# Attention on 32-row and 32-column tiles of TensorE's array, denominators turned to one row per query, layernorms over eight blocks at once

## The chip, the core and the metric

The kernel runs on one core of a Trainium2 chip. The metric is the device time of one execution in microseconds; the kernel before takes 4223.79 us (median of 3 runs, 4223.62 to 4225.08). The engines are named as in the profile: PE (TensorE matmuls), PEld (its weight loads), DVE (VectorE), ACT (ScalarE), POOL (GpSimd) and SP (the queue that issues most DMAs).

## The reference

32 sequences of 512 tokens, width 64, all in float32:

```python
h = W[x] + positions                                       # (32, 512, 64)
h = h + attention(layernorm(h))                            # windows of 128, shifted by 64, 8 heads of 8
h = h + experts(layernorm(h))                              # 4 experts, gates from a graph attention
# attention, for each window: q, k, v = split(xw @ qkv_weight.T + qkv_bias)
attn = softmax(q @ k.T * 8 ** -0.5 + bias_table[rel] + mask)
out = (attn @ v) @ proj_weight.T + proj_bias
# gates: graph of 16384 nodes with 262144 edges (sorted by dst in the kernel) and a loop on each node
e = leaky_relu(a_src[src] + a_dst[dst], 0.2)
agg = segment_sum(h_gat[src] * segment_softmax(e, dst), dst)
w, i = top_2(mean_over_heads(layernorm(agg)));  out = sum_e gate_e * (gelu(x @ W1[e] + b1[e]) @ W2[e] + b2[e])
```

## The kernel before, in words

There are 128 blocks, each one attention window of 128 tokens (tokens on the partitions). The program has no scheduler: each engine's instructions stand in the order in which its own function issues them, and semaphores (named in `S[...]`) join the engines. Four stages follow one another:

1. The edges are sorted on DVE, in part with transposes on PE (L897, L904), while POOL gathers the embeddings (L293).
2. The attention loop. Each engine has a function `attend(n)` that is called for n = -2 to 128; pass n works on several blocks at once: PE scores block n+1 while it turns the probabilities of block n and projects block n-1. In DVE's instruction stream, `second_level` follows the passes 28 to 31, `third_level` 58 and 59, and `addresses` 61 (L2_STEP, L3_STEP, ADDR_STEP): these search the sorted edges for each node's first edge and use rows that POOL gathers during the loop (L299, L302). After `addresses` POOL scatters a row per block (L308).
3. The expert stage: 32 chunks, each gated by 64 gathers on POOL (L316).
4. The end: gather of each node's last edge, gates, mixing, stores.

In the loop one block takes these steps. The layernorm of the block (DVE L563, its statistics by BN instructions L599, L609, its inverse root spread over passes) is transposed (PE L918) and copied (ACT L834). PE makes q and k stacked in one product (L936) and v in another (L937). DVE spreads k over eight heads: L590 multiplies 64 rows of k, repeated 8 times, by `hmask`, so that head h has zeros in all rows but its own eight. PE then makes the scores of four heads in each of two products over all 128 rows (L925). DVE adds the bias and takes the least value per query (L582, eight instructions), ACT exponentiates (L823, eight), PE transposes the eight 128x128 probability tiles (L930), ACT copies them out of PSUM in two halves (L838), and PE multiplies with v (L959). `v_mat` of a head is 128 columns wide, with v in the columns of its own head and ones in the head's columns of the upper half, so that one accumulation over eight heads leaves outputs in rows 0 to 63 and denominators, eight equal rows per head, in rows 64 to 127 of `bank_o`. DVE inverts these 64x128 denominators (L568), multiplies (L573), PE projects (L949), DVE adds to the residual (L606) and takes the statistics of the second layernorm (L612, L613); L555, L947, L850, L953 and L571 make the row of each block that the graph part uses.

All products are in float32. The profile shows each matmul as two weight loads and two passes, a transpose as one of each.

## Time and profile before

| | |
|---|---|
| median of 3 runs | 4223.79 us |
| the profiled execution | 4222.61 us, its span 4220.5 us |
| PE busy | 1299.9 us (31%) |
| DVE busy | 1878.0 us (44%) |
| ACT busy | 788.9 us (19%) |
| POOL busy | 2606.3 us (62%) |
| mean granted TensorE clock | 0.591 of 2.4 GHz |

The span is the time from the first to the last instruction; the profiled execution's time lies 2.1 us above its span and 1.2 us below the median. The busy shares are means over stages with different limits, so each stage is to be read by itself. The granted clock is given in the profile as a share of 2.4 GHz and has two levels here, 0.50 (1.2 GHz) and 1.00.

### The profile page before, as it was taken

What the parts mean: (1) busy time and instruction counts of PE and PEld (TensorE: products, weight loads), DVE (VectorE), ACT (ScalarE), POOL (GpSimd) and SP (SyncE); (2) the same over time, 40 slices, a digit from 0 to 9 for tenths busy, and PEclk for the clock granted to TensorE, in tenths of its full rate; (3) what the DMA queues carried; (4) which work ended last, traced back from release to release, by engine and by line L of the source; (5) the groups of instructions that cost most, each with busy time, mean ns of one, the idle gap of its engine ahead of it and who ended that gap; (6) DMA issues with size and microseconds to landing.
All of it is one profiled execution on the core that took longest, in us unless ns stands there. A gap on an engine that the chain in (4) does not pass through costs nothing.

```text
span 4220.5 us, 25819 instructions
## 1 busy us (share of the span) xinstructions
PE 1299.9 (31%) x6519; PEld 962.1 (23%) x6519; DVE 1878.0 (44%) x6337; ACT 788.9 (19%) x2135; POOL 2606.3 (62%) x2695
## 2 busy tenths in 40 slices
PE   0022069989998111211221121121121121121000
PEld 0011057767886000110110110110010010010000
DVE  8999999989996111211211211111121121121188
ACT  0011057667775000100100000000010010010000
POOL 5630065555112777777777777777777777777571
PEclk6555589999998555555555555555555555555555
DMA  2000033000000111111111111111111111111133
GB/s 92 16 12 0 10 21 21 11 15 7 4 4 5 26 24 24 37 24 24 26 35 24 24 37 24 24 37 24 24 38 24 24 37 24 24 37 23 39 96 95
DMA packets 168424, 117.61 MB, mean 28 GB/s; under 512 B 82432, under 2 KB 159029, under 8 KB 167381
## 3 DMA queue, kind: packets, MB, share of 16 engines
q0 software_dynamic: 86112, 37.70, 7.6%
q1 hardware_dynamic: 82165, 78.27, 5.8%
q8 instruction: 53, 0.87, 0.1%
q14 instruction: 94, 0.77, 0.1%
HBM read 62.46 MB, written 53.33 MB: 27 GB/s over the span
## 4 chain that ended last, share of the span: by engine, by line
POOL 47%; DVE 24%; issue 17%; PE 10%; DMA 1%; SPq 1%; ACT 0%; DVEq 0%; POOLq 0%
POOL room L316 46%; DVE room L377 5%; DVE room L378 5%; PE bank L959 3%; PE four L925 3%; DVE attn_room L582 2%; DVE late L590 2%; PE four L930 1%; DVE rden L568 1%; POOL late L329 1%; DMA room<-expert_out 1%; DVE room L794 1%; PE bank L953 0%; DVE room L463 0%; DVE cnt_f L464 0%
## 5 line engine op out<-in xcount | busy, mean ns | idle before, releaser
L316 POOL DMA_INDIRECT room<-node_rows,src_i x2048 | 1940.0, 947 | 624.1 <-issue 624.1
L665 DVE TENSOR_TENSOR lg<-room 128x256 f32<-128x256 f32 x32 | 13.6, 425 | 2107.4 <-DMA room<-node_rows,src_i 2107.4
L983 PE MATMUL bank<-xT,w_sb 65*128 65x512 f32 x256 | 230.2, 1081 | 2007.6 <-ACT xT L860 2007.6
L983 PEld LDWEIGHTS bank<-xT,w_sb 65*128 65x128 f32 x256 | 78.3, 321 | 2123.7 <-ACT xT L860 2022.1
L865 ACT ACTIVATE four<-ex 128x256 f32<-128x256 f32 x32 | 12.4, 388 | 2261.4 <-DVE ex L679 2261.4
L823 ACT ACTIVATE attn_room<-attn_room,nmin 128x128 f32<-128x128 f32 x1024 | 324.6, 393 | 35.7 <-DVE nmin L582 34.4
L308 POOL DMA_INDIRECT a_tab<-rows_sb,addr_i x128 | 123.3, 964 | 321.8 <-DVE rows_sb L571 238.3
L299 POOL DMA_INDIRECT room<-smp_tab,p_i x128 | 121.3, 947 | 318.5 <-DVEq L468 275.9
L959 PE MATMUL bank<-prT,late 128*128 128x128 f32 x2048 | 268.5, 286 | 0.0
L925 PE MATMUL four<-late,qT 128*128 128x512 f32 x512 | 249.1, 610 | 3.5 <-DVE late L590 2.9
L959 PEld LDWEIGHTS bank<-prT,late 128*128 128x128 f32 x2048 | 244.7, 196 | 3.9
L990 PEld LDWEIGHTS four<-w_sb,attn_room 128*128 128x128 f32 x1024 | 220.9, 332 | 89.2 <-ACT attn_room L863 89.2
L990 PE MATMUL four<-w_sb,attn_room 128*128 128x64 f32 x1024 | 226.0, 422 | 39.7 <-DVE eo L697 38.4
L293 POOL DMA_INDIRECT h_sb<-in_emb,tok_i x128 | 166.8, 1303 | 105.6 <-DMA h_sb<-in_emb,tok_i 55.9
L377 DVE TENSOR_TENSOR room<-room 128x512 f32<-128x512 f32 (+1 forms) x269 | 225.2, 837 | 11.4 <-ACT room L817 0.8
L582 DVE CUSTOM_DVE_ANT_0 attn_room<-rb_sb,four 128x128 f32<-128x128 f32 x1024 | 221.7, 274 | 5.2 <-PE four L925 5.0
L378 DVE TENSOR_TENSOR room<-room 128x512 f32<-128x512 f32 (+1 forms) x269 | 222.9, 829 | 0.0
L302 POOL DMA_INDIRECT room<-dst_tab,s_i x128 | 121.0, 946 | 92.5 <-DVE s_i L479 51.0
L838 ACT ACTIVATE prT<-four 128x512 f32<-128x512 f32 x256 | 139.1, 595 | 170.2 <-PE four L930 170.1
L590 DVE TENSOR_TENSOR late<-bank,hmask 64x1024 f32<-64x1024 f32 x128 | 154.7, 1209 | 2.0 <-PE bank L937 1.9
L329 POOL DMA_INDIRECT late<-scan_rows,end_i x128 | 130.8, 1022 | 40.1 <-issue 38.7
L930 PEld LDWEIGHTS four<-cst,attn_room 128*128 128x128 f32 x1024 | 120.8, 142 | 67.9 <-issue 67.3
(254 smaller groups left out, 2496.5 us busy)
## 6 DMA issues: line engine op xcount, KB each, us to landing
room<-node_rows,src_i POOLq DMA_INDIRECT x2048
scan_rows<-room SPq DMA_DIRECT2D x32, 768.0 KB, 4.9
expert_out<-eo SPq DMA_DIRECT2D x32, 512.0 KB, 3.0
room<-expert_out SPq DMA_DIRECT2D x16, 1024.0 KB, 5.8
a_tab<-xn_all SPq DMA_DIRECT2D x4, 1024.0 KB, 7.4
room<-a_tab SPq DMA_DIRECT2D x32, 128.0 KB
out<-h_sb SPq DMA_DIRECT2D x12, 256.0 KB, 5.9
room<-in_edges SPq DMA_DIRECT2D x2, 1024.0 KB, 5.9
```

The source lines that it names most:

```text
L293: gp.indirect_dma_start(h_sb[:, s * WIN + w, :], None, emb, bass.IndirectOffsetOnAxis(ap=tok_i[:, w, s:s + 1], axis=0)).then_inc(S["emb_ga ...
L316: gp.indirect_dma_start(nodes[:, c % 2, j, :], None, node_rows, bass.IndirectOffsetOnAxis(ap=src_i[:, c * C + j:c * C + j + 1], axis=0)).t ...
L329: gp.indirect_dma_start(end_rows[:, g % 2, b, :], None, scan_rows, bass.IndirectOffsetOnAxis(ap=end_i[:, g * GRP + b:g * GRP + b + 1], axi ...
L377: v.tensor_tensor(dst[0], src[0], src[1], ALU.min)
L378: return v.tensor_tensor(dst[1], src[0], src[1], ALU.max)
L582: last = v.tensor_tensor_reduce(out=ss[:, h, :], in0=rb_sb[:, mask, h, :], in1=s_ps[half][:, (h % 4) * P:(h % 4 + 1) * P], scale=1.0, scal ...
L590: v.tensor_tensor(km[0:D, :, :], bank_q[0:D, 0:P].rearrange("p (a k) -> p a k", a=1).to_broadcast([D, NH, P]), hmask[:, :].rearrange("p (h ...
L823: last = a.activation(pr[:, h, :], ss[:, h, :], ACT.Exp, bias=nmin[:, h:h + 1], scale=-1.0)
L925: t.matmul(s_ps[half], qT[:, :], km[:, 4 * half:4 * half + 4, :], start=True, stop=True).then_inc(S["s_mm"], 1)
L959: last = t.matmul(bank_o[:, 0:P], v_mat[n % 2][:, h, :], prT[:, h, :], start=h == 0, stop=h == NH - 1)
L983: t.matmul(hid_ps[e % 2][:, :], w1_sb[:, e, :], xT2[:, :, :], start=True, stop=True).then_inc(S["hid_mm"], 1)
L990: last = t.matmul(p_ps[e // 2][:, col:col + D], hh[:, e, k * P:(k + 1) * P], w2_sb[:, e, :], start=True, stop=True)
```

## The change

Scores: q and k get a place in 128 rows, heads i and i+4 in the 32-row strip i. k is copied twice under a mask (kx, 128x256), and four products of 32 rows each, one per strip, make two heads' scores each (L987). Output: v of a head stands in 32 columns (8 columns v, one of ones) and each head's product writes 32 rows of PSUM, heads h and h+4 the same ones (L1027). Denominators: the raw output is copied (L637), a product with a selecting matrix turns the denominators to one row per query (L1020), DVE inverts 128x12 numbers (L653), spreads them (L656), PE transposes them back (L1031) and DVE multiplies (L619) one pass later. Layernorms: sums, centering, squares and scaling run over eight blocks in one instruction, in slots of the passes that `norms(n, k)` picks. The projection comes a pass later, rows for the graph part go in pairs, and the loop has one more pass (n = -2 to 129). The bank in which probabilities are transposed has room for one half, so `turn` and `turned` alternate with other work. `second_level`, `third_level` and `addresses` are moved to passes 37, 79 and 82.

```diff
-        hmask = sb("hmask", [D, NH])
-        qkvw_sb = sb("qkvw_sb", [P, 3 * D])
+        qkvw_sb = sb("qkvw_sb", [P, 2 * P + D])
...
+        qx = sb("qx", [P, P])
+        kx = sb("kx", [P, 2, P])
+        late = sb("late", [P, 2560])
+        v_room = [late[:, k * 272:(k + 1) * 272].rearrange("p (g x) -> p g x", g=2) for k in range(3)]
+        v_put = [room_k[:, :, 0:P].rearrange("p g (i c) -> p g i c", c=32)[:, :, :, 0:HD] for room_k in v_room]
+        v_tile = [late[:, k * 272:k * 272 + 2 * P].rearrange("p (h c) -> p h c", c=32) for k in range(3)]
...
+        score = [quarter[h % 4][:, h // 4 * P:(h // 4 + 1) * P] for h in range(NH)]
         s_ps, p_ps = quarter[0:2], quarter[2:4]
...
-        L2_STEP, L3_STEP, ADDR_STEP = 28, 58, 60
+        L2_STEP, L3_STEP, ADDR_STEP = 37, 79, 81
...
+            def ln_root(part):
+                if part == 0:
+                    return v.tensor_scalar(ln_var[:, :], ln_var[:, :], 1.0 / D, EPS, ALU.mult, ALU.add)
+                return root_op(part, ln_y[:, :], ln_var[:, :], ln_t[:, :])
+            def ln_mean(k, o):
+                return v.tensor_reduce(ln_sum[:, k * OCT:(k + 1) * OCT], oct_of(h_sb, o), AX.X, ALU.add)
+            def ln_center(k, o):
+                return v.scalar_tensor_tensor(oct_of(xn_all, o), over_d(ln_sum[:, k * OCT:(k + 1) * OCT]), -1.0 / D, oct_of(h_sb, o), ALU.mult, ALU.add)
+            def ln_square(o):
+                return v.tensor_tensor(sq, oct_of(xn_all, o), oct_of(xn_all, o), ALU.mult)
+            def ln_spread(k):
+                return v.tensor_reduce(ln_var[:, k * OCT:(k + 1) * OCT], sq, AX.X, ALU.add)
+            def ln_apply(k, o):
+                return v.tensor_tensor(oct_of(xn_all, o), oct_of(xn_all, o), over_d(ln_y[:, k * OCT:(k + 1) * OCT]), ALU.mult)
+            def norms(n, k):
+                r, o1, o2 = n % OCT, n // OCT + 2, n // OCT - 1
...
+                elif (r, k) == (2, 1) and gone:
+                    dve.wait_ge(S["resid_done"], (o2 + 1) * OCT)
+                    after("mean2", ln_mean(1, o2))
...
             def attend(n):
...
-                    inverse = do.mark(v.reciprocal(rden[:, :], bank_o[D:P, 0:P]))
...
+                if 0 <= n - 2 < NB:
+                    dve.wait_ge(S["rdT_mm"], n - 1)
+                    dve.wait_ge(S["raw_ready"], n - 1)
+                    v.tensor_tensor(oT[:, :], o_raw, bank_y[:, 0:P], ALU.mult).then_inc(S["oT_ready"], 1)
+                norms(n, 0)
                 if 0 <= n + 1 < NB:
                     mask = (n + 1) % WIN // (WIN - 1)
+                    dve.wait_ge(S["s_mm"], n + 2)
                     for half in range(2):
-                        dve.wait_ge(S["s_mm"], 2 * (n + 1) + half + 1)
                         if n >= 0:
                             dve.wait_ge(S["probs"], 2 * n + half + 1)
                         for h in range(4 * half, 4 * half + 4):
-                            last = v.tensor_tensor_reduce(out=ss[:, h, :], in0=rb_sb[:, mask, h, :], in1=s_ps[half][:, (h % 4) * P:(h % 4 + 1) * P], scale=1.0,
+                            last = v.tensor_tensor_reduce(out=ss[:, h, :], in0=rb_sb[:, mask, h, :], in1=score[h], scale=1.0,
                                                           scalar=3.0e38, op0=ALU.add, op1=ALU.min, accum_out=nmin[:, h:h + 1])
                         last.then_inc(S["nmin_ready"], 1)
...
+                        if half == 0:
+                            norms(n, 1)
+                if 0 <= n - 1 < NB:
+                    dve.wait_ge(S["o_mm"], n)
+                    if n > 1:
+                        dve.wait_ge(S["oT_ready"], n - 1)
+                    v.tensor_copy(o_raw, bank_o[:, 0:P]).then_inc(S["raw_ready"], 1)
+                norms(n, 2)
+                if 0 <= n - 2 < NB:
+                    dve.wait_ge(S["proj_mm"], n - 1)
+                    v.tensor_tensor(h_sb[:, n - 2, :], h_sb[:, n - 2, :], bank_y[:, P:P + D], ALU.add).then_inc(S["resid_done"], 1)
+                m = n - LAST - 1
+                if m >= 0 and m % 2 == 0 and m < NB - LAST:
+                    dve.wait_ge(S["gat_mm"], m + 2)
+                    v.tensor_copy(rows_sb[:, m:m + 2, :], bank_y[:, 448:448 + 2 * ROW].rearrange("p (w f) -> p w f", f=ROW)).then_inc(S["rows_ready"], 2)
+                norms(n, 3)
                 if n + 2 < NB:
...
-                    v.tensor_tensor(km[0:D, :, :], bank_q[0:D, 0:P].rearrange("p (a k) -> p a k", a=1).to_broadcast([D, NH, P]),
-                                    hmask[:, :].rearrange("p (h a) -> p h a", a=1).to_broadcast([D, NH, P]), ALU.mult).then_inc(S["km_ready"], 1)
...
-                    do(v.bn_stats(stat[:, 1, (n - 1) % LN, :], h_sb[:, n - 1, :]))
...
+                    dve.wait_ge(S["kqv_mm"], n + 3)
+                    v.tensor_tensor(kx[:, :, :], bank_x[:, 0:P].rearrange("p (a k) -> p a k", a=1).to_broadcast([P, 2, P]),
+                                    wide(head_mask).to_broadcast([P, 2, P]), ALU.mult).then_inc(S["k_ready"], 1)
+                if 0 <= n - 1 < NB:
+                    dve.wait_ge(S["den_mm"], n)
+                    do(v.reciprocal(rd8, bank_y[:, 496:496 + SEL]))
+                norms(n, 4)
+                if 0 <= n - 1 < NB:
+                    v.tensor_copy(rdx.rearrange("p (i c) -> p i c", c=32)[:, :, 0:3 * HD].rearrange("p i (g d) -> p i g d", d=HD),
+                                  rd8.rearrange("p (g i a) -> p i g a", g=3, a=1).to_broadcast([P, 4, 3, HD])).then_inc(S["rdx_ready"], 1)
...
+            def turned(n, half):
+                act.wait_ge(S["pT_mm"], 2 * n + half + 1)
+                a.activation(prT[:, 4 * half:4 * half + 4, :], bank_t[:, :].rearrange("p (h k) -> p h k", h=4), ACT.Copy).then_inc(S["pT_ready"], 1)
             def attend(n):
...
-                    a.activation(v_wide[(n + 1) % 2][:, :, 0:HD], bank_q[:, P:P + D].rearrange("p (h d) -> p h d", h=NH), ACT.Copy).then_inc(S["v_ready"], 1)
                 if n + 2 < NB:
                     act.wait_ge(S["xT_mm"], n + 3)
...
+                    a.activation(xT[0:D, :], bank_x[0:D, 320:320 + P], ACT.Copy).then_inc(S["xT_ready"], 1)
                 if 0 <= n < NB:
...
-                        a.activation(prT[:, 4 * half:4 * half + 4, :], p_ps[half].rearrange("p (h k) -> p h k", h=4), ACT.Copy).then_inc(S["pT_ready"], 1)
+                    if n:
+                        act.wait_ge(S["o_mm"], n)
+                    turned(n, 0)
                 if 0 <= n + 1 < NB:
                     exps(n + 1, 0)
...
-                    a.activation(qT[0:D, :], bank_q[D:P, 0:P], ACT.Copy).then_inc(S["q_ready"], 1)
+                if 0 <= n < NB:
+                    turned(n, 1)
                 if 0 <= n + 1 < NB:
                     exps(n + 1, 1)
...
+                if n + 2 < NB:
+                    act.wait_ge(S["k_ready"], n + 3)
+                    if n >= -1:
+                        act.wait_ge(S["s_mm"], n + 2)
+                    a.activation(qx[:, :], bank_x[:, P:2 * P], ACT.Copy).then_inc(S["q_ready"], 1)
+                    a.activation(v_put[(n + 2) % 3], bank_x[:, 2 * P:2 * P + D].rearrange("p (g i d) -> p g i d", g=2, d=HD), ACT.Copy).then_inc(S["v_ready"], 1)
+                m = n - LAST
+                if m >= 0 and m % 2 == 0 and m < NB - LAST:
+                    act.wait_ge(S["xT2_mm"], m + 2)
+                    act.wait_ge(S["resid_done"], n - 1)
+                    a.activation(xT2[0:D, m % WIN:m % WIN + 2, :], bank_y[0:D, 192:192 + 2 * P].rearrange("p (w k) -> p w k", k=P), ACT.Copy).then_inc(S["xT2_ready"], 2)
...
+            def turn(n, half):
+                pe.wait_ge(S["probs"], 2 * n + half + 1)
+                if n or half:
+                    pe.wait_ge(S["pT_ready"], 2 * n + half)
+                for h in range(4 * half, 4 * half + 4):
+                    last = t.transpose(bank_t[:, (h % 4) * P:(h % 4 + 1) * P], pr[:, h, :], ident)
+                last.then_inc(S["pT_mm"], 1)
             def attend(n):
                 if n + 2 < NB:
...
+                    pe.wait_ge(S["xn_ready"], ((n + 2) // OCT + 1) * OCT)
+                    if n > -2:
+                        pe.wait_ge(S["v_ready"], n + 2)
+                    t.transpose(bank_x[0:D, 320:320 + P], xn_all[:, n + 2, :], ident).then_inc(S["xT_mm"], 1)
                 if 0 <= n + 1 < NB:
...
+                    pe.wait_ge(S["k_ready"], n + 2)
                     pe.wait_ge(S["q_ready"], n + 2)
                     if n >= 0:
                         pe.wait_ge(S["nmin_ready"], 2 * n + 2)
...
-                        t.matmul(s_ps[half], qT[:, :], km[:, 4 * half:4 * half + 4, :], start=True, stop=True).then_inc(S["s_mm"], 1)
+                    for i in range(4):
+                        rows = slice(32 * i, 32 * i + 32)
+                        last = t.matmul(quarter[i][:, 0:2 * P], qx[rows, :], kx[rows, :, :], start=True, stop=True)
+                    last.then_inc(S["s_mm"], 1)
                 if 0 <= n < NB:
...
+                    turn(n, 0)
+                m = n - LAST
+                if 0 <= n - 2 < NB:
+                    pe.wait_ge(S["oT_ready"], n - 1)
+                if m >= 0 and m % 2 == 0 and m < NB - LAST:
+                    pe.wait_ge(S["xn2_ready"], m // OCT * OCT + OCT)
+                    for k in range(2):
+                        t.transpose(bank_y[0:D, 192 + k * P:192 + (k + 1) * P], xn_all[:, m + k, :], ident).then_inc(S["xT2_mm"], 1)
+                m -= 1
+                if m >= 0 and m % 2 == 0 and m < NB - LAST:
+                    pe.wait_ge(S["xT2_ready"], m + 2)
+                    for k in range(2):
+                        t.matmul(bank_y[:, 448 + k * ROW:448 + (k + 1) * ROW], xT2[0:D, m % WIN + k, :], wg_sb[:, :], start=True, stop=True).then_inc(S["gat_mm"], 1)
+                if 0 <= n - 2 < NB:
+                    t.matmul(bank_y[:, P:P + D], oT[:, :], projw_sb[:, :], start=True, stop=True).then_inc(S["proj_mm"], 1)
                 if n + 2 < NB:
                     pe.wait_ge(S["xT_ready"], n + 3)
...
-                    t.matmul(bank_q[:, 0:P], qkvw_sb[:, 0:P], xT[:, :], start=True, stop=True)
-                    t.matmul(bank_q[:, P:P + D], xT[:, :], qkvw_sb[:, P:P + D], start=True, stop=True).then_inc(S["kq_mm"], 1)
...
+                    for k in range(2):
+                        t.matmul(bank_x[:, k * P:(k + 1) * P], qkvw_sb[:, k * P:(k + 1) * P], xT[:, :], start=True, stop=True)
+                    t.matmul(bank_x[:, 2 * P:2 * P + D], xT[:, :], qkvw_sb[:, 2 * P:2 * P + D], start=True, stop=True).then_inc(S["kqv_mm"], 1)
+                if 0 <= n < NB:
+                    turn(n, 1)
+                if 0 <= n - 1 < NB:
+                    pe.wait_ge(S["raw_ready"], n)
                     if n > 1:
                         pe.wait_ge(S["resid_done"], n - 1)
...
+                    if m >= 0 and m < NB - LAST:
+                        pe.wait_ge(S["rows_ready"], m // 2 * 2 + (0 if m % 2 else 2))
+                    if m + 1 >= 0 and m + 1 < NB - LAST:
+                        pe.wait_ge(S["xT2_ready"], (m + 1) // 2 * 2 + 2)
+                    t.matmul(bank_y[:, 496:496 + SEL], o_raw, den_sel, start=True, stop=True).then_inc(S["den_mm"], 1)
                 if 0 <= n < NB:
                     pe.wait_ge(S["v_ready"], n + 1)
                     for h in range(NH):
                         if h % 4 == 0:
                             pe.wait_ge(S["pT_ready"], 2 * n + h // 4 + 1)
-                        last = t.matmul(bank_o[:, 0:P], v_mat[n % 2][:, h, :], prT[:, h, :], start=h == 0, stop=h == NH - 1)
+                        part = slice(32 * (h % 4), 32 * (h % 4) + 32)
+                        last = t.matmul(bank_o[part, 0:P], v_tile[n % 3][:, h, :], prT[:, h, :], start=h < 4, stop=h >= 4)
                     last.then_inc(S["o_mm"], 1)
...
+                if 0 <= n - 1 < NB:
+                    pe.wait_ge(S["rdx_ready"], n)
+                    t.transpose(bank_y[:, 0:P], rdx, ident).then_inc(S["rdT_mm"], 1)
```

PE, one pass in the middle of the loop, before (`late` is v_mat in L959 and km in L925, `cst` the identity in a transpose):

```order
L918 MATMUL bank<-cst,xn 64x128
L925 MATMUL four<-late,qT 128x512 x2
L930 MATMUL four<-cst,attn_room 128x128 x8
L936 MATMUL bank<-xT,qkvw_sb 128x128
L937 MATMUL bank<-qkvw_sb,xT 128x64
L947 MATMUL bank<-cst,xn_all 64x128
L949 MATMUL bank<-projw_sb,oT 128x64
L953 MATMUL bank<-wg_sb,xT 128x24
L959 MATMUL bank<-prT,late 128x128 x8
```

and after, an odd pass (an even one has L997, two transposes, in the place of L1002; `late` is v_tile in L1027, o_raw in L1020, rdx in L1031):

```order
L979 MATMUL bank6<-cst,xn_all 64x128
L987 MATMUL four<-kx,qx 128x256 x4
L971 MATMUL bank0<-cst,attn_room 128x128 x4
L1002 MATMUL bank7<-wg_sb,xT2 128x24 x2
L1004 MATMUL bank7<-projw_sb,oT 128x64
L1008 MATMUL bank6<-xT,qkvw_sb 128x128 x2
L1009 MATMUL bank6<-qkvw_sb,xT 128x64
L971 MATMUL bank0<-cst,attn_room 128x128 x4
L1020 MATMUL bank7<-cst,late 128x12
L1027 MATMUL bank1<-prT,late 32x128 x8
L1031 MATMUL bank7<-cst,late 128x128
```

The two score products of 512 columns became four of 256, the v products write 32 rows each instead of 128, L1020 and L1031 are new, there is one product more in front of v (L1008), and the transposes of probabilities stand in two halves.

ACT, the same place, before (the probabilities' copies together, qT between the two halves of the exponentials):

```order
L831 ACTIVATE late<-bank 128x8x8
L834 ACTIVATE xT<-bank 64x128
L838 ACTIVATE prT<-four 128x512 x2
L823 ACTIVATE attn_room<-attn_room,nmin 128x128 x4
L843 ACTIVATE qT<-bank 64x128
L823 ACTIVATE attn_room<-attn_room,nmin 128x128 x4
L850 ACTIVATE xT<-bank 64x128
```

and after, an odd pass:

```order
L880 ACTIVATE xT<-bank 64x128
L875 ACTIVATE prT<-bank 128x512
L870 ACTIVATE attn_room<-attn_room,nmin 128x128 x4
L875 ACTIVATE prT<-bank 128x512
L870 ACTIVATE attn_room<-attn_room,nmin 128x128 x4
L895 ACTIVATE qx<-bank 128x128
L896 ACTIVATE late<-bank 128x2x4x8
```

The copies of q and v have moved behind both halves of the exponentials, and the second copy of probabilities between the halves.

## Rows read from the trace of the kernel before

**Rows 1.** The page: granted clock in forty slices (tenths); costliest group of instructions

```profile
PEclk6555589999998555555555555555555555555555
...
L316 POOL DMA_INDIRECT room<-node_rows,src_i x2048 | 1940.0, 947 | 624.1 <-issue 624.1
```

**Rows 2.** Chain of waits from 1099.6 us: start, duration, engine, tile, line, count

```profile
1099.61 1.72 PE four L925 x4
1101.33 0.87 PE four L930 x8
1102.20 0.22 PE bank L936 x2
...
1103.20 1.98 PE bank L959 x16
1105.18 0.11 PE bank L918
1105.29 1.72 PE four L925 x4
```

**Rows 3.** Groups of instructions, 1000 to 1300 us, DVE: count, busy, mean ns

```profile
L590 DVE TENSOR_TENSOR late<-bank,hmask 64x1024 f32<-64x1024 f32 x53 | 64.1, 1209 | 0.0
L568 DVE RECIPROCAL rden<-bank 64x128 f32<-64x128 f32 x53 | 50.8, 959 | 3.8 <-PE bank L959 2.3
...
L535 DVE TENSOR_TENSOR h_sb<-h_sb,pe_sb 128x256 f32<-128x256 f32 x10 | 4.1, 409 | 0.0
```

**Rows 4.** Timeline from 1200 us: start, duration, engine, instruction

```profile
1200.06 1.27 ACT L823 ACTIVATE attn_room<-attn_room,nmin 128x128 f32<-128x128 f32 x4
...
1201.36 0.27 ACT L843 ACTIVATE qT<-bank 64x128 f32<-64x128 f32 x1
...
1201.53 1.26 ACT L823 ACTIVATE attn_room<-attn_room,nmin 128x128 f32<-128x128 f32 x4
...
1204.14 1.04 PE L930 MATMUL four<-cst,attn_room 128*128 128x128 f32 x8
...
1204.78 1.08 ACT L838 ACTIVATE prT<-four 128x512 f32<-128x512 f32 x2 [1.41 <-PE four L930]
```

**Rows 5.** Timeline of the first passes, from 559 us

```profile
559.43 0.22 ACT L831 ACTIVATE late<-bank 128x64 f32<-128x64 f32 x1 [0.97 <-DVE late L590]
...
559.46 3.77 PE L925 MATMUL four<-late,qT 128*128 128x512 f32 x4 [1.09 <-DVE late L590]
...
561.57 0.29 DVE L582 CUSTOM_DVE_ANT_0 attn_room<-rb_sb,four 128x128 f32<-128x128 f32 x1 [2.17 <-PE four L925]
...
562.52 1.28 ACT L823 ACTIVATE attn_room<-attn_room,nmin 128x128 f32<-128x128 f32 x4 [2.71 <-DVE nmin L582]
```

**Rows 6.** Timeline from 734 us, PE at half clock

```profile
734.55 0.53 PE L949 MATMUL bank<-projw_sb,oT 128*128 128x64 f32 x2
...
735.01 0.62 PE L953 MATMUL bank<-wg_sb,xT 64*128 64x24 f32 x2
...
735.56 3.78 PE L959 MATMUL bank<-prT,late 128*128 128x128 f32 x16
...
739.13 0.42 PE L918 MATMUL bank<-cst,xn 128*64 128x128 f32 x1
```

**Rows 7.** Windows: start:end, length; busy PE, PEld, DVE, ACT, POOL; granted clock; DMA

```profile
210.00:212.00 2.00, 1.77 (x9) 1.48 (x7) 1.12 (x3) 1.39 (x3) 1.08 (x2) 0.62 0.00 0
...
214.00:216.00 2.00, 1.38 (x8) 1.32 (x8) 1.17 (x3) 1.78 (x3) 1.02 (x2) 0.73 0.08 21
...
1352.00:1354.00 2.00, 2.00 (x4) 0.66 (x3) 0.00 (x0) 0.82 (x2) 1.01 (x2) 0.50 0.00 0
```

**Rows 8.** Timeline of PE alone, around 208, 1349 us

```profile
208.21 3.56 PE L897 MATMUL four<-cst,room 128*128 128x128 f32 x16 [185.39 <-DVEq L405]
...
1349.52 7.19 PE L983 MATMUL bank<-xT,w_sb 65*128 65x512 f32 x8 [0.68 <-ACT xT L860]
```

**Rows 9.** Waits of DVE, 915 to 930 us

```profile
DVE room L486 <- issue: 8.9, 1, 8.9
```

More of the change, by code:

```diff
@@ L30, in lm_tower_kernel @@
     EPS = 1e-5
-    LN = 8
-    LAST = 2 * LN
+    OCT = 8
+    LAST = 2 * OCT
+    SEL = 12
     ctx = ExitStack()
```

274 lines of the change are left out of this document (116 added, 158 removed).

## The prediction

> **What bounds the kernel now.** Read the page first. In the forty slices the granted clock is at eight or nine tenths only in slices 6 to 13, where the attention loop lies, and at five behind it [rows 1]. The long part behind it is POOL's: 2048 gathers, 1940.0 us busy and 624.1 us between them [rows 1]. The change leaves these 2564 us alone and does not reach under them; what it does to the loop, it does to the whole. So only the time of one pass of the loop counts.
>
> Second, the chain of waits in the middle of the loop. It never leaves PE: L925 starts at 1099.61 and again at 1105.29, so a block takes 5.68 us, of which the scores are 1.72, the probabilities' transposes 0.87, q and k 0.22, the products with v 1.98 [rows 2]. PE is the bound at the full clock. A pass of 512 columns takes 1.72 / 4 = 0.43 us, one of 128 columns in L936 0.22 / 2 = 0.11. DVE is nearly as full: it has 1.21 us in spreading k and 0.96 in inverting 64x128 denominators for every block [rows 3].
>
> Third, the clock. It stood at 0.50 before 208 us. Sixteen 128x128 transposes, without a gap in 3.56 us from 208.21 [rows 8], raised it (0.62 in the mean of 210 to 212), and it fell again in 214 to 216 after a stretch with gaps [rows 7]. In the expert stage eight passes of 65 rows by 512 columns follow each other without a gap for 7.19 us [rows 8], and the clock stays at 0.50 [rows 7]. So a PE that is never idle is not granted the full clock by that alone: passes over 65 of the 128 rows did not raise it where full ones, in half the time, did. In the old loop the first long run is four full-height passes of the scores, 3.77 us from 559.46 [rows 5].
>
> **The change, part by part.** The new loop starts at the low clock as well, and it has no such run. The scores are passes of 32 rows, the products with v passes of 32 columns, and between the transposes in two halves stand light passes (12 or 24 columns moved). My first step is therefore that the clock stays at 0.50 for the whole loop. PE's time for a block at that clock, from rows at that clock:
>
> - full transposes: 16 took 3.56 us [rows 8], 0.22 each. Eight of probabilities, one of xn, one for xT2 (two in every second pass), one of rdx (new): 11 x 0.22 = 2.45 us.
> - q and k: two products, four passes of 0.22 (L959: 16 passes from 735.56 to 739.13 [rows 6]) = 0.89.
> - v and the projection: two passes each like L949, 735.01 - 734.55 = 0.46 each [rows 6], 0.92.
> - the graph rows: two passes like L953, 735.56 - 735.01 = 0.55 [rows 6]. The denominators (L1020, new) have the same form with 12 columns: 0.55 too; between 0.46 and 0.55 by the two rows. Together 1.10.
>
> That is 5.36 us without scores and v. The scores are eight passes of 256 columns, each 0.43 at the low clock (half of 512 columns, at half speed, from the 0.43 of rows 2); the products with v are 16 passes of 0.22. How far they overlap, no row of before shows. One after another they take 3.44 and 3.57 us; all four tiles abreast 2 x 0.43 = 0.86 and 4 x 0.22 = 0.89. I take the middle: PE keeps the passes in their order, and both passes of one product need the same tile, so that a product's second pass can run only beside the first pass of the next product. That makes 5 steps instead of 8 and 9 instead of 16: 2.15 and 2.01 us. Sum: 5.36 + 2.15 + 2.01 = 9.5 us a block. Draining between tile forms is in it only as far as L953, a 64-row form, has it; L953 costs 0.09 more than L949, so four changes of form in a pass add up to 0.4, and I keep this for the range.
>
> A page would have it cheaper. The Trainium skill's page "TensorE: Matmul & The Clock Gate", Part 3, measured 3.07 times the speed for four row tiles and 2.38 times for three column tiles. By it the two terms are 3.44 / 3.07 = 1.1 and 3.57 / 2.38 = 1.5 us, an estimate that gives 8.0 us a block and 4510 us; no run here shows it yet.
>
> Is another engine later than PE? The loop through all engines: DVE's first half of the scores to ACT's start, 562.52 - 561.57 = 0.95 [rows 5]; four exponentials, 1201.36 - 1200.06 = 1.30; a copy of probabilities, 0.48 (two take 1.08, one of them 0.60 with its tail) [rows 4]; four exponentials, 1.30; q's copy 0.17 [rows 4], v's 0.22 [rows 5]; on PE the transpose of xn with its load, 0.3; the scores, 2.15; and 0.40 until DVE starts (561.57 is 2.11 behind 559.46, with two passes of 0.86 in between [rows 5]). The new order makes this a circle, since q and v are copied behind both halves and the scores of the next block wait for them: 7.3 us. That is less than 9.5, so PE stays the bound. DVE gets lighter: 1.21 becomes one instruction of 128x256, 0.41 as L535 [rows 3]; 0.96 becomes a tenth of the columns plus two copies of about 0.2. Eleven layernorm instructions of 512 columns per eight blocks cost at most 0.82 each (twice L535), 1.1 us a block, for BN instructions of about as much. All this lies beside PE's 9.5 us and counts nothing; if the clock were high, it would lie inside the circle's slack, up to 0.2 us.
>
> What goes: DVE's wait before `third_level`, 8.9 us [rows 9], since the gathers are then long done. `second_level` and its kin cost the same at another pass.
>
> Sum against the profiled execution's own time: 128 blocks x (9.5 - 5.68) = +489, less 8.9, is +480; 4222.6 + 480 = 4703, and 1.2 more against the median. I say 4700 us.
>
> **The rivals.**
>
> A, low clock and all four tiles abreast: 5.36 + 0.86 + 0.89 = 7.1, just under the circle, which is 6.0 with the shorter scores; with some waiting 7.3. +1.6 x 128 - 9: 4420 us. For it speaks that the tiles are independent; against it, that each product has two passes.
>
> B, low clock and no overlap at all (the change doesn't do what it says): 5.36 + 3.44 + 3.57 = 12.4 us, +860 - 9: 5075 us. For it speaks that weight loads of 128 columns stand before each pass; against it, nothing in the rows.
>
> C, the full clock, since PE is never long idle. The circle then sets the pace: 0.95 + 1.30 + 0.48 + 1.30 + 0.17 + 0.22 + 0.2 + X + 0.25 = 4.87 + X (the last term from 1204.78: the fourth transpose of L930 is through at 1204.58 [rows 4]). X is the scores at the full clock: 1.08 in steps gives 5.95 us and 4250; 1.72 one by one gives 6.6 and 4335. Against C stand the 7.19 us of 65-row passes that left the clock at 0.50.
> The Trainium skill's same page, Part 1, says that the clock follows how busy PE has been recently; a PE that is full would then be granted 2.4 GHz, which is rival C. Its Part 4 says that transposes do not raise the clock; the trace disagrees, as 16 of them did.
>
> D, the other side: the full clock and all four score tiles abreast. One mechanism, in the scores L987: X = 0.43, 5.3 us a block, -49 - 9: 4165 us. It is faster than before from X below 0.88 on. If the circle did not bind either, DVE and ACT with some 4.2 us each would, 4030 us; that is the lowest end.
>
> **How the numbers follow.** Low clock with stepwise overlap 0.50 (own range 4600 to 4805, from 8.7 to 10.3 us a block, by the overlap's uncertainty and the drains); A 0.12; B 0.12; C 0.13; D 0.13. A difference under 0.2% is about what a measurement of this kernel cannot tell from none. Faster: D, 0.12 of it. Same: 0.03, the edge between C and D. Slower: the rest, 0.85. The range of 8 in 10 runs from 4250, at C's lower end, to 4950, between the forecast and B; it leaves out D and most of B.
>
> **What would show it.** The clock row of the changed kernel: 0.5 in all slices of the loop if step one is right, 8 and 9 if not. The chain of waits there: PE alone for the forecast, ACT's exponentials, the copies of q and v and the scores in turn for C or D. The starts of L987's eight passes: 5 steps, 2 or 8; the same for L1027 in 9, 4 or 16. The distance from one L979 to the next: 9.5 us. DVE's wait before `third_level` gone. POOL's 2564 us unchanged. The forecast is wrong if any 20 us stretch in the middle of the loop shows the full clock.

## The result, and the profile after

The changed kernel took 4504.18 us (median of 4 runs, 4498.57 to 4507.13) against 4224.24 us for the kernel before on the same chip (4223.62 to 4225.08). The ratio is 1.0661, with a 95% interval of 1.0643 to 1.0679: it is slower by 280 us. The forecast was 4700 us, the range 4250 to 4950. The sign and the range held; the point was 196 us too high, and it was reached by a way that the trace does not bear out. The ratios here and in the table below are estimated from the single executions, so they differ a little from the ratio of two medians, and that of e8_second_turn_early leaves out one execution (4414.77 us) that ran in a slower state.

The page of the changed kernel, granted clock in forty slices and the costliest group, answers to [rows 1]:

```profile
PEclk6555586666666655555555555555555555555555
...
L322 POOL DMA_INDIRECT room<-node_rows,src_i x2048 | 1942.6, 949 | 624.0 <-issue 624.0
```

The gathers behind the loop cost what they did (2566.6 us against 2564.1). The loop is longer: the first and the last pass of the score products start at 562.8 and 1599.5 us, where the kernel before has 559.5 and 1323.3. That is 1036.7 against 763.8 us, +273 of the +280. A mean pass (127 steps) went from 6.01 to 8.16 us. And the clock's row reads 8 for one slice and 6 for eight, where it was 8 and 9.

That row is a mean over two very different stretches. Windows of the changed kernel (start:end, length; busy PE, PEld, DVE, ACT, POOL; granted clock; DMA), early in the loop, the middle, and two single passes of the middle:

```profile
600.00:620.00 20.00, 15.96 (x156) 11.48 (x155) 13.77 (x89) 14.53 (x48) 15.10 (x16) 0.91 0.41 28
...
900.00:1180.00 280.00, 226.02 (x1592) 162.87 (x1590) 143.78 (x865) 141.46 (x459) 107.57 (x113) 0.65 0.04 8
...
1099.89:1108.67 8.78, 6.31 (x50) 4.54 (x50) 3.34 (x25) 4.32 (x14) 0.00 (x0) 0.69 0.01 2
1108.67:1117.22 8.55, 8.08 (x53) 5.83 (x52) 3.98 (x29) 4.06 (x13) 0.00 (x0) 0.50 0.00 1
```

In the first passes the clock is high. In the middle it changes within a pass: 0.69 in the even pass from 1099.89, and 0.50, the lower of its two levels (1.2 GHz), in the odd one behind it.

**The first passes.** The chain of waits (start, duration, engine, tile, line, count) of one of them:

```profile
603.14 0.27 PE bank L979
603.41 0.64 PE four L987 x8
604.05 0.60 PE bank L971 x4
...
604.74 0.60 ACT prT L875
605.33 0.84 ACT attn_room L870 x3
606.17 0.23 issue
606.40 0.58 ACT prT L875
606.98 1.17 ACT attn_room L870 x4
608.14 0.16 ACT qx L895
608.31 0.12 ACT late L896
608.42 0.14 issue
608.56 0.27 PE bank L979
```

From one L979 to the next are 5.42 us, and most of the chain is ACT's: both halves of the exponentials, both copies of turned probabilities, the copies of q and v, and only then, on PE, L979 and the scores. This is the circle of rivals C and D: D gave 5.3 us. It is shorter than the 5.68 us of [rows 2], so here the changed kernel is the faster one.

**The middle.** From pass 16 on, the rows for the graph stage are made as well (L997 and L1002). The chain of the two passes whose windows stand above:

```profile
1099.89 1.17 PE four L987 x8
1101.06 1.05 PE bank L971 x4
1102.10 0.43 PE bank L997 x2
1102.53 0.32 PE bank L1004 x2
1102.85 0.53 PE bank L1008 x4
1103.38 0.17 PE bank L1009 x2
1103.55 0.46 PE bank L971 x4
...
1104.53 1.26 ACT attn_room L870 x4
1105.79 0.16 ACT qx L895
1105.95 0.11 ACT late L896
1106.06 0.27 ACT xT L901
1106.33 0.14 issue
1106.47 0.57 PE bank L1020 x2
1107.04 1.01 PE bank L1027 x16
1108.05 0.41 PE bank L1031
1108.46 0.21 PE bank L979
1108.67 1.17 PE four L987 x8
```

And the timeline of PE alone (the bracket is the idle time ahead of the instruction, and what ended it):

```profile
1106.47 0.57 PE L1020 MATMUL bank<-cst,late 128*128 128x12 f32 x2 [2.47 <-ACT xT L901]
1106.97 1.08 PE L1027 MATMUL bank<-prT,late 128*32 128x128 f32 x16
```

Two things are new. In an even pass PE's product for the denominators, L1020, waits 2.47 us for a copy on ACT: L901 copies the second activations out of the bank in which L1020 wants to write, and stands behind both halves of the exponentials and the copies of q and v. The waits of PE between 1000 and 1300 us, total, times and longest:

```profile
PE bank L1020 <- ACT xT L901: 45.8, 18, 2.7
PE bank L979 <- ACT late L896: 8.4, 18, 0.8
```

The v products behind L1020 wait with it, and on DVE the inverting of the denominators (L653, 58.3 us in 33 times). The other new thing is the clock. L1008's four passes take 0.53 us at 1102.85, the speed of the full clock; after the wait the scores take 1.17 us where they took 0.64 in the early passes, and in the whole odd pass that follows PE is busy 8.08 of 8.55 us at 0.50. So the even pass loses time to a wait, and the odd one to a clock at half. The full clock is granted mostly while PE stands: it is 1.00 from 1103 to 1106 us, and the wait begins at 1104.00. And it does not come back as soon as PE is busy again: from 1106.47 to about 1116.3 us PE works without a gap, and the clock stays at 0.50, there and on to 1140 us.

DVE behaved as priced. Its groups between 1000 and 1300 us (count, busy us, mean ns, idle ahead), which answer to [rows 3]:

```profile
L649 DVE TENSOR_TENSOR kx<-bank,cst 128x256 f32<-128x256 f32 x36 | 15.1, 419 | 10.0 <-PE bank L1009 10.0
...
L653 DVE RECIPROCAL late<-bank 128x12 f32<-128x12 f32 x36 | 8.3, 232 | 58.4 <-PE bank L1020 58.3
...
L552 DVE TENSOR_REDUCE ln_sum<-h_sb 128x8 f32<-128x512 f32 x10 | 6.8, 679 | 0.0
```

### The profile page after: what moved, and what is told of

It is laid out like the page before. It is cut to its first block, busy times and chain, and to the rows that moved or that the text cites. A ratio compares the mean times of both kernels' runs of the same rounds, so it can differ in the third digit from the quotient of the medians.

```text
span 4504.2 us, 28166 instructions
## 1 busy us (share of the span) xinstructions
PE 1403.4 (31%) x7671; PEld 983.8 (22%) x7671; DVE 1701.8 (38%) x5759; ACT 780.0 (17%) x2079; POOL 2615.4 (58%) x2695
## 3 DMA queue, kind: packets, MB, share of 16 engines
q8 instruction: 64, 1.05, 0.1%
## 4 chain that ended last, share of the span: by engine, by line
POOL 44%; issue 17%; DVE 16%; PE 15%; ACT 6%; DMA 1%; SPq 1%; ACTq 0%; DVEq 0%; POOLq 0%
POOL room L322 43%; DVE room L383 5%; DVE room L384 5%; PE bank L971 4%; ACT attn_room L870 4%; PE four L987 3%; PE bank L1008 2%; PE bank L1027 1%; PE bank L1002 1%; PE bank L1004 1%; PE bank L979 1%; PE bank L1020 1%; POOL late L335 1%; ACT prT L875 1%; PE bank L1009 1%
## 5 line engine op out<-in xcount | busy, mean ns | idle before, releaser
L971 PE MATMUL bank<-cst,attn_room 128*128 128x128 f32 x1024 | 236.5, 375 | 0.7 <-ACT prT L875 0.7
L383 DVE TENSOR_TENSOR room<-room 128x512 f32<-128x512 f32 (+1 forms) x269 | 225.1, 837 | 11.4 <-ACT room L864 0.8
L875 ACT ACTIVATE prT<-bank 128x512 f32<-128x512 f32 x256 | 152.3, 595 | 340.7 <-PE bank L971 339.8
L971 PEld LDWEIGHTS bank<-cst,attn_room 128*128 128x128 f32 x1024 | 171.1, 204 | 74.5 <-issue 73.5
L987 PE MATMUL four<-kx,qx 32*128 32x256 f32 x1024 | 141.7, 639 | 0.7 <-issue 0.7
L736 DVE TENSOR_TENSOR_SCAN room<-ex,room,four 128x64 f32<-128x64 f32 x496 | 132.5, 350 | 4.5
L948 PE MATMUL four<-cst,room 128*128 128x128 f32 x112 | 27.2, 425 | 337.7 <-DVEq L411 185.4
```

What stands on the lines that cost most here:

```text
L383: v.tensor_tensor(dst[0], src[0], src[1], ALU.min)
L875: a.activation(prT[:, 4 * half:4 * half + 4, :], bank_t[:, :].rearrange("p (h k) -> p h k", h=4), ACT.Copy).then_inc(S["pT_ready"], 1)
L971: last = t.transpose(bank_t[:, (h % 4) * P:(h % 4 + 1) * P], pr[:, h, :], ident)
L987: last = t.matmul(quarter[i][:, 0:2 * P], qx[rows, :], kx[rows, :, :], start=True, stop=True)
```

## The experiments

Three questions were open. Do the tiles run side by side? What do the wait for L901 and the fallen clock cost, and does the first bring about the second? And is the slower time owed to the tiled products at all, or to the order of the work around them? All ratios are to runs of the kernel before on the same chip.

| kernel | median, us | ratio (95%) | loop, us | clock, 900 to 1180 us |
|---|---|---|---|---|
| before | 4224.24 | | 764 | 0.97 |
| after | 4504.18 | 1.0661 (1.0643 to 1.0679) | 1037 | 0.65 |
| e1_copy_early | 4311.81 | 1.0211 (1.0194 to 1.0228) | 843 | 0.79 |
| e2_fill | 4300.58 | 1.0176 (1.0159 to 1.0193) | 835 | 0.96 |
| e3_one_strip | 4804.39 | 1.1371 (1.1348 to 1.1394) | 1342 | 0.57 |
| e4_fill_both | 4260.25 | 1.0075 (1.0059 to 1.0092) | 790 | 0.99 |
| e5_reordered | 4144.03 | 0.9799 (0.9783 to 0.9815) | 671 | 0.95 |
| e6_den_early | 4156.66 | 0.9838 (0.9821 to 0.9854) | 691 | 0.95 |
| e7_act_dve_moves | 4300.49 | 1.0192 (1.0163 to 1.0220) | 831 | 0.78 |
| e8_second_turn_early | 4382.34 | 1.0335 (1.0288 to 1.0381) | 914 | 0.68 |
| e9_e7_second_turn_early | 4527.12 | 1.0700 (1.0669 to 1.0730) | 1062 | 0.61 |

"Loop" is the time from the first to the last start of a pass of the score products in the profiled execution.

**e1_copy_early: the copy that L1020 waits for, ahead of the second exponentials.**

```diff
 def attend(n):            # ACT
     exps(n + 1, 0)
+    copy_rows_in(n)       # L901, even passes
     turned(n, 1)
     exps(n + 1, 1)
     ... copies of q and v
-    copy_rows_in(n)
```

> Only ACT's copy for the graph rows (L901) is moved, from behind both halves of the exponentials to between them. Theory A (this copy's place is the cause: L1020 on PE waits for it 2.5 us in every second pass, and that idle time also lets the clock fall): the wait goes, passes take the 5.4 us that they have in the first 18 passes, the granted clock in the loop is above 0.85, and the total is 4180 to 4230 us. Theory B (the clock falls because the tiled passes are light, whatever PE waits for): only the waiting itself, 1.25 us for each of 112 blocks, is won, the clock stays near 0.65 and the total is 4350 to 4400 us.

Measured 4311.81 us, 192 less than the changed kernel. It lies between the ranges of the two theories and in neither (4180 to 4230 and 4350 to 4400). The wait fell from 2.5 us a time to at most 1.3 (11.4 us in 12 times, between 900 and 1180 us), and the granted clock in that stretch rose from 0.65 to 0.79, though no product had been touched. In the chain of waits the scores, as line L990, appear at both speeds, seven microseconds apart:

```profile
1004.19 1.17 PE four L990 x8
...
1011.42 0.64 PE four L990 x8
```

The gain is larger than the wait itself. In every second of 112 passes some 2 us went, 112 us in all; the other 80 us came together with the higher clock. So theory B's fixed clock is wrong, and theory A's clock above 0.85 was not reached: the wait of L1020 is only a part of PE's idle time (L982, which is L979 of the changed kernel, waits 21.1 us in 34 times in the same stretch).

**e2_fill: the same wait, filled.** Five products into columns that nobody reads stand ahead of L1020's wait, in even passes; the wait's cause stays as it is.

```diff
+for k in range(5):        # PE, ahead of L1020, even passes
+    t.matmul(bank_o[:, 256:512], ident, cst[:, 0:256], start=True, stop=True)
```

> The changed kernel with five float32 matmuls of 256 columns of the identity put on PE just ahead of the wait of L1020 for L901, in every second pass (their results are not used). Theory A: the wait of 2.5 us is filled with work instead of idle time, so the clock rises to over 0.9 while the wait stays as long; passes take 5.4 and about 7.2 us in turn and the total is 4270 to 4330 us, faster than the changed kernel. Theory B: the clock stays near 0.65 or the added work lengthens the pass; the total is 4504 us or more.

Measured 4300.58 us: more work for PE and 204 us less time. PE's window between 900 and 1180 us:

```profile
900.00:1180.00 280.00, 241.98 (x2175) 183.20 (x2175) 185.32 (x1070) 173.27 (x564) 121.76 (x126) 0.96 0.06 10
```

The clock stays at 0.96. The fillers, which are line L1020 in this kernel, stand in its chain of waits:

```profile
1008.22 2.40 PE bank L1020 x10
```

That is about as long as the idle time was, so nothing was won there; the gain is the clock's, as theory A had it. So the small tiles, which are the same in both kernels, do not hold the clock down by themselves; what PE does in these 2.5 us of every second pass decides it. The fillers use all 128 rows, though, so this run does not tell idle time ended from full-height work added; e5_reordered below has a clock of 0.95 without any filler, and e3_one_strip shows that idle time is not all.

**e3_one_strip: all four score products on the same 32 rows.** Heads 1 to 3 and 5 to 7 get the scores of heads 0 and 4, so that part of the computation is left out; sizes and counts are the same.

```diff
-rows = slice(32 * i, 32 * i + 32)
+rows = slice(0, 32)
```

> The changed kernel with all four score products on rows 0 to 31 of qx and kx (the scores are then those of heads 0 and 4 only). Theory A (four strips run abreast, and that makes the eight passes of L987 take 1.17 us at the low clock): they now take 8 x 0.43 = 3.4 us at the low clock, a pass of the loop gets 1.2 to 2.2 us longer and the total is 4650 to 4800 us. Rival (passes of 32 rows are quick by themselves, or the records mislead): L987 stays near 1.2 us and the total near 4504 us.

Measured 4804.39 us. In its chain of waits:

```profile
1001.92 3.71 PE four L987 x8
1005.62 1.05 PE bank L971 x4
```

The eight passes take 3.71 us on one strip, 1.17 us on four (at 1099.89 and 1108.67 above). A pass of 256 columns takes 0.46 us at this clock, so 1.17 is two and a half of them, not eight and not five: four passes run together, and both passes of a product do so. The 2.54 us are about what the loop got longer, 305 us over 127 passes being 2.40 each; that is above the 1.2 to 2.2 that I expected, and the total 4 us above its range.

The run says something on the clock as well. Its windows early in the loop and in the middle:

```profile
576.00:686.00 110.00, 100.64 (x556) 76.31 (x556) 50.17 (x302) 52.77 (x169) 83.69 (x87) 0.63 0.41 27
...
900.00:1180.00 280.00, 243.19 (x1186) 182.03 (x1185) 126.40 (x652) 104.62 (x337) 121.98 (x128) 0.57 0.05 8
```

Between 576 and 686 us PE is busy 91% of the time and none of its waits is longer than 1.1 us, and yet the clock is 0.63. The changed kernel, busy for only 80% of 600 to 620 us, has 0.91 there. The one edit is to the scores, whose 32-row passes now run one after another and not four abreast. So how the small tiles are laid out does bear on the clock, beside PE's idle time.

**e4_fill_both: e1 with a filler in each remaining gap.** It has one filler ahead of L1020 and two ahead of L979, in every pass.

```diff
+for k in range(2):        # PE, ahead of L979
+    t.matmul(bank_o[:, 256:512], ident, cst[:, 0:256], start=True, stop=True)
...
+t.matmul(bank_o[:, 256:512], ident, cst[:, 0:256], start=True, stop=True)   # ahead of L1020
```

> The kernel with ACT's copy moved (e1) plus idle-time filling on PE in every pass: one float32 matmul of 256 columns of the identity behind the wait for o_raw, and two ahead of the wait of L979 for v's copy (results not used). In e1 passes still take 6.6 us in the middle at a granted clock of 0.79. Theory A (what is left of the loss is the low clock, and idle time on PE causes it): the clock is 0.95 or more, passes take 5.4 to 5.6 us and the total is 4180 to 4240 us. Rival (the passes for the graph rows lengthen the circle themselves): the clock is up and the passes still take over 6 us, total 4270 or more; or the filler itself lengthens the pass, total above e1's 4312.

Measured 4260.25 us at a clock of 0.99, still 0.75% slower than before. The clock is what theory A gave; the time lies above its range and below that of the rival. The fillers are no longer free. PE alone makes the chain of waits around 1100 us, and the fillers are in it, L981 ahead of L979 and L1019 ahead of L1020:

```profile
1099.81 0.87 PE bank L981 x4
...
1103.52 0.69 PE bank L1019 x2
```

So the run shows that the clock can be held at 0.99, and not how fast the old order would be with it.

**e5_reordered: the same arithmetic in another order.** DVE copies the new scores' factor kx right behind the scores; ACT copies q, v and the second activations ahead of the second exponentials; PE turns the inverse denominators a pass later, behind the scores, makes k, q and v ahead of its wait for oT, and the denominators behind the v products. DVE also makes oT, the output times its inverse denominators, between the two halves of the scores and no longer ahead of them.

```diff
 # DVE
-oT (n - 2)
 scores into ss, nmin, first half
+oT (n - 2)
 scores into ss, nmin, second half
+kx
 ... o_raw copy, residual, graph rows
-kx
 # ACT
+copies of q, v and (even passes) second activations
 exps(n + 1, 1)
-copies of q, v and (even passes) second activations
 # PE
 scores(n + 1)
+transpose(rdx of n - 2)
 turn(n, 0)
+products for k, q, v (n + 2)
 ... graph rows, projection
-products for k, q, v (n + 2)
 turn(n, 1)
-denominators (n - 1)
 v products (n)
-transpose(rdx of n - 1)
+denominators (n - 1)
```

> The changed kernel with four moves and the same arithmetic: DVE spreads k right behind the scores; ACT copies q, v and the graph rows between the halves of the exponentials; PE transposes the spread denominators (L1031) a pass later, behind the scores, and makes the denominators' product behind the products with v; q, k and v of the next block come ahead of the wait for oT. Theory (the circle through exponentials, q and v copies, scores sets the pace of the changed kernel, and the idle time in it the clock): the circle is cut, PE is nearly full, the clock is above 0.95, a pass takes 4.6 to 5.2 us and the total is 4080 to 4170 us, faster than before. Rival (tile forms or the PSUM traffic hold the pass at 5.4 us or more): 4190 us or more.

Measured 4144.03 us: 2.0% faster than the kernel before and 360 us faster than the changed one, with every tile as in the changed kernel. Its clock between 900 and 1180 us is 0.95 and a mean pass 5.28 us, a little above the 5.2 that I expected at most; PE is busy for 238 of the 280 us, and so not nearly full. So neither the tiles nor the transposed denominators make the changed kernel slow. What it still waits for there:

```profile
ACT prT L880 <- PE bank L976: 57.5, 82, 2.2
DVE late L658 <- PE bank L1037: 42.9, 52, 1.7
```

**e6_den_early: e5 with the denominators ahead of the v products on odd passes.**

```diff
 # DVE: o_raw copy, then kx (e5: kx, then o_raw copy)
 # PE
+if n % 2: denominators()
 v products (n)
-denominators()
+if n % 2 == 0: denominators()
```

> The reordered kernel (e5_reordered) with two further moves: on VectorE the copy of the layernorms' sums stands ahead of the copy of the scores, and on odd passes TensorE's product of the denominators stands ahead of the four v products. A pass of e5_reordered takes about 5.13 us at a full clock, and its trace shows VectorE waiting for the product that turns the inverse denominators 48.4 us in 60 passes. If the circle runs through that wait, a pass falls to about 4.8 us and the time to 4100 to 4135 us. Rival: ScalarE's wait for the turning of the probabilities (64.9 us in 94 passes) is what ends last, and the moves hand nothing on: 4140 to 4150 us, as e5_reordered.

(The expectation names the moved copies otherwise than the edit has them: it is o_raw's copy that stands ahead of kx, and there are eight v products.) Measured 4156.66 us, 12 us more than e5, which is above the ranges of theory and rival alike. Between 900 and 1180 us the wait for the denominators shrank (32.7 us in 40 times) and PE's own waits grew from 41 to 48 us: it makes 2395 passes in that window, in e5 2471. As the rival had it, the wait with the large total was not the one that set the pace.

**e7_act_dve_moves: e5 without its moves on PE, and without that of oT on DVE.**

```diff
 # DVE
 scores into ss, nmin
+kx
 ... residual, graph rows
-kx
 # oT ahead of the scores, as in the changed kernel; ACT as in e5
```

> The changed kernel with only the moves on VectorE (copy of the scores right behind the scores) and ScalarE (the copies of q, v and the second activations ahead of the second half's exponentials); TensorE's order is that of the changed kernel. My theory: these moves take away the wait of the second activations' product, but the circle over the turned inverse denominators stays on TensorE; a pass takes 5.4 to 5.7 us and the time is 4190 to 4240 us if the clock stays up, up to 4300 us if the remaining waits let it fall. Rival: TensorE's order is not needed, and the time is that of e5_reordered, 4135 to 4155 us.

Measured 4300.49 us at a clock of 0.78: the upper end of what my theory gave with a falling clock, and far from the rival; a mean pass takes 6.54 us. Of the 360 us between the changed kernel and e5, 204 come with the moves of kx on DVE and of the copies on ACT, and the other 156 only with PE's moves and that of oT together. L1020 still waits for the second activations' copy (L899 here), and for DVE's copy of the graph rows as well, between 900 and 1180 us:

```profile
PE bank L1020 <- ACT xT L899: 29.6, 21, 1.6
...
PE bank L1020 <- DVE rows_sb L649: 15.1, 20, 1.3
```

**e8_second_turn_early: the changed kernel with the second turning ahead of k, q and v.** ACT's second exponentials overwrite what the second turning reads, so they can't start before it.

```diff
 # PE
 ... graph rows, projection
+turn(n, 1)
 products for k, q, v (n + 2)
-turn(n, 1)
```

> The changed kernel with one move: on TensorE the turning of the second half of the probabilities stands ahead of the products for k, q and v, not behind them. In the changed kernel's chain of waits at the half clock TensorE's scores, turnings, graph rows, projection and k, q, v products (5.97 us) and ScalarE's second four exponentials and copies (1.5 us) follow one another, since these exponentials overwrite the probabilities that the second turning reads; together a pass of 8.55 us. My theory, that this series sets the pass at the low clock: the 1.28 us of the k, q and v products leave the series and fill TensorE's idle time behind it, a pass falls by 0.9 to 1.3 us or, if the clock rises with it, more: 4300 to 4390 us. Rival: only the wait of the second activations' product in every second pass matters for the time, and that is filled but not shortened: 4440 to 4510 us.

Measured 4382.34 us, 122 less than the changed kernel, with the clock almost as low (0.68). The four executions spread more than those of the other kernels, from 4347.70 to 4414.77 us, all below the changed kernel's. A mean pass went from 8.16 to 7.20 us. The wait of L1020 is still there, shorter (33.6 us in 18 times: 1.9 each, 2.5 before). It lies in the range of my theory; but the odd passes of the changed kernel leave PE only 0.47 us idle, so most of the gain can't be the series that I had written down for them. How it splits between the shorter wait and the clock stays open.

**e9_e7_second_turn_early: e7 with that same move.**

> The kernel e7_act_dve_moves (4300 us, granted clock 0.78 in its middle) with the same one move on TensorE. If the series of TensorE's middle work and ScalarE's second exponentials is what e7 still has, and what the faster reordered kernel had lost (4144 us), the time falls to 4150 to 4230 us and the clock in the middle is 0.9 or more. Rival: what the reordered kernel gained over e7 came from the turning of the inverse denominators a pass later, not from this series, and the time stays at 4270 to 4310 us.

Measured 4527.12 us: neither expectation, and slower than e7 by 227 us. The move that helped the changed kernel hurts here. Its waits between 900 and 1180 us:

```profile
DVE kx L635 <- PE bank L1011: 63.8, 33, 2.9
...
ACT qx L893 <- DVE kx L635: 26.7, 33, 1.0
```

In e7 kx stands right behind the scores on DVE, and q's copy ahead of the second exponentials on ACT. Both need the products for k, q and v, which now come later; DVE stands for 1.9 us a pass, with the output copy and the residual sum queued behind kx, and ACT with the exponentials behind qx. In the changed kernel both stand at the end of their engine's row, where the delay costs nothing. The clock fell to 0.61. So the order of one engine can't be judged without the others'. The series that this run was to remove is not what keeps e7 behind e5: with the products for k, q and v made later, the earlier turning gives nothing. The rival, the inverse denominators turned a pass later, was not tried by itself.

## Why the prediction was right or wrong

**Step one, the clock at 0.50 for the whole loop: wrong.** It rested on two things in the rows: the 65-row passes that left the clock at 0.50 [rows 8], and the lack of any run of full-height passes in the new loop. But the new loop starts at a high clock (0.91 at 600 us), e2 holds it at 0.96 and e4 at 0.99 with full-height fillers, and e5 at 0.95 with none, all with the same 32-row and 32-column tiles. The prediction took the step from one long run of 65-row passes to a loop in which small tiles stand between full transposes and products, and it did not have the wait of 2.5 us in every second pass, with which the clock fell. Its sense that PE's busy time alone does not bring the full clock was sound: e3 is busy for 91% of its early passes at 0.63, and the changed kernel stays at 0.50 for 10 us of unbroken work from 1106.47. The prediction's own test, a 20 us stretch at the full clock, was nearly met at 600 us (0.91), and by a stretch that is not the loop's middle. In the middle the value was 0.65.

The rule of the Trainium skill that the prediction weighed ("TensorE: Matmul & The Clock Gate", Part 1: the clock follows how busy PE has been recently) agrees with e2, where filling PE's idle time raised the clock from 0.65 to 0.96. Busy time over a long stretch does not tell the clock by itself, though: e3 was busy for 243 of 280 us at 0.57, and e2 for 242 at 0.96.

**Step two, the overlap: wrong, rival A's was right.** I let a product's second pass run only beside the next product: five steps for the scores, 2.15 us, and nine for v, 2.01. At half clock the trace has 1.17 us for the eight score passes and 1.01 for the 16 of v, and e3 shows what one after another costs (3.71). The two terms were 1.98 us too large. All four abreast, as A had them (0.86 and 0.89), was 0.43 too small. The page's factors of the Trainium skill (same page, Part 3) gave 1.1 and 1.5; the first agrees with the measured 1.17; the second, which the page has for three column tiles where v has four, is above the measured 1.01. That the estimate by these factors, 4510 us, lies 6 us from the result is luck: it too has the half clock throughout and no wait.

**PE's other work at half clock: 5.36 us, a little too small.** The odd pass at 1108.67 is busy 8.08 us; less 1.17 and 1.01 this leaves 5.90. The 5.36 is a mean of odd and even passes; an odd pass by itself, with both products for the graph rows (1.10) and no transposes for them (less 0.22), comes to 5.69. The 0.2 that is missing lies in L1004, 0.62 (I had 0.46), and the turnings, 1.05 + 0.87 (I had 1.76); the graph rows were dear enough (0.98). Rival A's 7.1 us of work for a block was too low by this and by the 0.43 of the tiles.

**The wait of L1020 for L901: missed.** No case had it. The prediction's sum moved the instruction, and named for L1020 only its duration (0.55; 0.57 measured); of what stands ahead of the copy on ACT it said nothing, though its own circle contains these very exponentials.

**The circle: right, with X mis-sized.** 4.87 + X with X = 0.43 gave 5.3 us; the early passes have 5.42 and a score time of 0.64, with which the sum gives 5.51. Rival D's mechanism held there, up to pass 16. That its 4165 us lie near e5's 4144 bears nothing out, since e5 cuts this circle.

**Off the path: right.** POOL's 2566.6 us unchanged; kx 0.419 us (0.41); the big layernorm instructions 0.68 (at most 0.82); nothing of them in the chain at half clock. The wait of 8.9 us on DVE [rows 9] is gone.

**The pass of the kernel before: 5.68 us, too small.** That is one pass at the full clock. The mean pass of its loop was 6.01, and so the sum put some 42 us on the change that the kernel before was already paying.

How 4700 came within 196 us of 4504: the half clock for the whole loop and the poor overlap (1.98 us a pass) were too dear, and the missed wait and the other work too cheap. These errors of opposite sign made a pass 9.5 us instead of 8.16: (9.5 - 8.16) x 127 is 170 us. With the 42 us that makes 212, and the DVE wait of 8.9 us and small terms take the rest back to 196. It was the right side for the wrong reason; with step two done right, step one alone would have given A, 4420 us, which is too low.

What stays open: how e8's gain is split, what each of e5's moves on PE and that of oT is worth, and how much of the low clock is PE's idle time and how much the light work around it: no run puts a filler of small tiles into the wait. Row tiles for the scores without the other parts of the change were not tried: the change gives each of the four row tiles a bank of its own, and in the kernel before the probabilities hold two of these four.

## What to carry to other kernels

When a change makes PE lighter, look for the first wait in its new order and fill or move that: here 2.5 us idle in every second pass cost 200 us by the clock, and five full-height products that nobody reads gave them back. For every instruction moved behind others, ask who writes or reads the same bank or buffer, and follow that engine's row up to the copy that frees it. Of the orders tried, only the two that changed three engines together (e5 and e6) made the kernel with the tiles faster than the one before, by 2.0% and 1.6%; one engine's move gained 122 us with one neighbour order and lost 227 with another.

## What was not expected of the hardware

- A wait of 2.5 us in every second pass went with a granted clock of 0.65, the same wait filled with full-height products with 0.96 (e2). Small tiles in the mix allow 0.95 without fillers (e5).
- A busy PE alone is not enough: 91% busy with the scores' 32-row passes one after another, and no wait above 1.1 us, it had 0.63 (e3, 576 to 686 us).
- Products in float32 on four 32-row tiles overlap in both of their passes: eight passes of 256 columns in 1.17 us at half clock and 0.64 at the full one, against 3.71 us on one strip at half clock. Sixteen passes on four 32-column tiles took 1.01 us at half clock.
- The clock can change within a pass of 9 us: L1008 ran at full speed at 1102.85, and L1020 to L987 at half speed from 1106.47.
